# New stage orders for the four compute engines of a fused attention, feed-forward and RWKV kernel

### Which function is being tuned?

```python
x = x + attention(layernorm(x))   # 16 query heads, 4 key/value heads of 128; q and k
                                  # normalised per head and rotated; causal softmax
x = x + ffn(layernorm(x))         # w_down @ (silu(w_gate @ x) * (w_up @ x)), hidden 1024
x = x + rwkv(layernorm(x))        # time mix (key, receptance, value, output) and
                                  # channel mix (key, value, gate), own layernorms
x = x + ffn(layernorm(x))         # the same feed-forward weights again
```

### Which lines change?

All four lists are rewritten from beginning to end; no stage is added or dropped, and nothing else in the kernel differs, the loads included. The `warm` stages sum to the same counts. Some `first`, `second`, `rotate` and weight stages change hands between GpSimd and VectorE. Shown are the beginnings, and the stretch around the RWKV layer's first products.

```diff
 TENSOR_ORDER = stages_of("""
-    warm.11 turnx.0 warm.11 project.0.0 project.0.1 warm.7 turnx.1 project.0.2 project.1.0 warm.9 warm.2
-    turnq.0.0 warm.2 turnq.0.1 project.1.1 project.1.2 turnq.0.2 warm.5 warm.2 scores.0.0 scores.0.1 project.2.0
-    project.2.1 scores.0.2 turnp.0.0 turnq.1.0 turnq.1.1 turnq.1.2 project.2.2 sums.0.0 project.3.0 scores.1.0
-    turnp.0.1 turnp.0.2 scores.1.1 project.3.1 scores.1.2 turnq.2.0 turnq.2.1 project.3.2 sums.0.1 turnq.2.2
...
-    down.1.5 proj.0.0 down.1.6 down.1.7 proj.0.1 proj.0.2 rturn.1.0 warm.4.1 warm.8.1 rout.0 proj.1.0 warm.4.1
-    rturn.0.1 proj.1.1 proj.1.2 key.0.0 key.0.1 key.0.2 rout.1 key.0.3 cr.0 val.0.0 rturn.1.1 val.0.1 val.0.2
...
+    warm.11 turnx.0 warm.11 project.0.0 turnx.1 project.0.1 warm.2 warm.7 warm.2 project.0.2 warm.2 project.1.0
+    warm.9 turnq.0.0 turnq.0.1 project.1.1 turnq.0.2 project.1.2 warm.5 scores.0.0 scores.0.1 project.2.0
+    project.2.1 scores.0.2 turnp.0.0 turnq.1.0 turnq.1.1 project.2.2 turnq.1.2 sums.0.0 project.3.0 scores.1.0
+    turnp.0.1 turnp.0.2 scores.1.1 project.3.1 turnq.2.0 scores.1.2 turnq.2.1 project.3.2 turnq.2.2 sums.0.1
...
+    down.1.6 down.1.7 proj.0.1 proj.0.2 rturn.1.0 warm.8.1 rout.0 warm.4.1 proj.1.0 rturn.0.1 warm.4.1 proj.1.1
+    proj.1.2 key.0.0 key.0.1 key.0.2 rout.1 cr.0 key.0.3 val.0.0 rturn.1.1 val.0.1 val.0.2 val.0.3 key.1.0
+    key.1.1 key.1.2 key.1.3 fturn.2 val.1.0 cr.1 up.2.0 up.2.1 up.2.2 val.1.1 down.2.0 val.1.2 val.1.3 down.2.1
...
 """)
 SCALAR_ORDER = stages_of("""
-    wgsum.0.1 wghi.0.0 xhi.0 wghi.0.1 wghi.1.0 square.0.0 wohi.0 square.0.1 normalise.0.0 xhi.1 normalise.0.1
-    wohi.1 square.0.2 wghi.1.1 vhi.0 square.1.0 fwhi.0 fwhi.1 normalise.0.2 normalise.1.0 fwhi.2 qhi.0.0
-    square.1.1 qhi.0.1 square.1.2 qhi.0.2 vhi.1 fwhi.3 normalise.1.1 wghi.2.0 normalise.1.2 exps.0.0 square.2.0
-    exps.0.1 square.2.1 phi.0.0 normalise.2.0 qhi.1.0 qhi.1.1 normalise.2.1 qhi.1.2 exps.0.2 square.2.2 ohi.0.0
...
+    wgsum.0.1 xhi.0 wghi.0.0 wghi.0.1 wghi.1.0 square.0.0 wohi.0 square.0.1 xhi.1 normalise.0.0 wohi.1
+    normalise.0.1 square.0.2 fwhi.0 vhi.0 fwhi.1 square.1.0 normalise.0.2 fwhi.2 qhi.0.0 qhi.0.1 normalise.1.0
+    square.1.1 qhi.0.2 fwhi.3 square.1.2 wghi.1.1 vhi.1 normalise.1.1 wghi.2.0 normalise.1.2 exps.0.0 square.2.0
+    exps.0.1 square.2.1 phi.0.0 normalise.2.0 qhi.1.0 qhi.1.1 normalise.2.1 exps.0.2 qhi.1.2 square.2.2 ohi.0.0
...
 """)
 GPSIMD_ORDER = stages_of("""
-    lnroot.0 wglo.0.1 lnroot.1 power.0.0 power.0.1 first.0.0 first.0.1 power.0.2 power.1.0 power.1.1 power.1.2
-    first.1.1 second.1.1 power.2.0 power.2.1 second.2.0 wglo.2.0 power.2.2 second.2.1 first.2.1 power.3.0
-    power.3.1 rotate.2.2 second.3.1 power.3.2 first.3.0 first.3.1 power.4.0 rotate.3.0 rotate.3.2 power.4.1
-    wglo.3.0 wglo.3.1 first.4.0 power.4.2 rotate.4.0 power.5.0 first.4.1 rotate.4.2 power.5.1 power.5.2 fwlo.0
-    second.5.1 power.6.0 power.6.1 first.6.1 second.6.0 power.6.2 fwlo.2 rotate.6.0 power.7.0 power.7.1
-    second.6.2 rotate.6.2 first.7.1 power.7.2 second.7.1 first.7.2 second.7.2 rotate.7.1 rotate.7.2 froot.0
-    rwlo.1 hlo.0.2 hlo.0.3 froot.1 hlo.0.7 rroot.0.0 rroot.0.1 rroot.1.0 mixlo.1.0 yroot.0 mixlo.1.2 rroot.1.1
...
+    lnroot.0 lnroot.1 wglo.0.1 power.0.0 power.0.1 first.0.0 power.0.2 power.1.0 rotate.0.2 power.1.1 power.1.2
+    first.1.1 power.2.0 power.2.1 first.2.0 second.2.0 power.2.2 second.2.1 second.2.2 power.3.0 power.3.1
+    rotate.2.2 second.3.0 power.3.2 power.4.0 rotate.3.1 first.4.0 rotate.3.2 power.4.1 power.4.2 second.4.1
+    power.5.0 power.5.1 second.5.0 fwlo.4 power.5.2 power.6.0 second.5.2 first.5.1 power.6.1 rotate.5.2
+    power.6.2 power.7.0 power.7.1 power.7.2 wolo.3 first.7.1 rotate.7.0 rotate.7.1 froot.0 rwlo.3 hlo.0.2
+    hlo.0.1 hlo.0.4 froot.1 hlo.0.5 hlo.0.7 hlo.1.1 rroot.0.0 rroot.0.1 rroot.1.0 rroot.1.1 mixlo.1.0 yroot.0
...
 """)
 VECTOR_ORDER = stages_of("""
-    lnstat.0 wgsum.0.0 lnx.0 wgcen.0.0 lnstat.1 wgcen.0.1 wglo.0.0 wgsum.1.0 wgsum.1.1 xlo.0 wgcen.1.0 scaled
-    lnx.1 tables.0 tables.1 wgcen.1.1 second.0.0 xlo.1 wglo.1.0 wgsum.2.0 wgsum.2.1 vlo.0 rotate.0.0 second.0.1
-    rotate.0.1 wgcen.2.0 fwlo.1 second.0.2 second.1.0 first.0.2 qlo.0.0 rotate.0.2 first.1.0 qlo.0.1 qlo.0.2
-    vlo.1 wglo.1.1 wgcen.2.1 maxima.0.0 rotate.1.0 maxima.0.1 first.1.2 rinv.0.0 rotate.1.1 norm.0.0 second.1.2
-    wolo.0 plo.0.0 rotate.1.2 maxima.0.2 qlo.1.0 first.2.0 wgsum.3.0 qlo.1.1 rinv.0.1 qlo.1.2 rotate.2.0
...
-    rwlo.5 gate.1.0 rwlo.0 hlo.1.0 fadd.0 gate.1.1 rstat.0 hlo.1.1 gate.1.2 rwlo.6 gate.1.3 hlo.1.2 ryhat.0
-    gate.1.4 hlo.1.3 ry.0 diff.0.0 mix.0.0 gate.1.5 hlo.1.4 mixlo.0.0 hlo.1.5 gate.1.6 mix.0.1 hlo.1.6 mix.0.2
-    gate.1.7 mixlo.0.1 hlo.1.7 floor.0 mixlo.0.2 fadd.1 rstat.1 gr.0 ryhat.1 ge.0 o.0 diff.1.0 orest.0 mix.1.0
...
+    lnstat.0 wgsum.0.0 wgcen.0.0 lnx.0 lnstat.1 wgcen.0.1 wglo.0.0 wgsum.1.0 xlo.0 wgsum.1.1 wgcen.1.0 lnx.1
+    wgcen.1.1 scaled tables.0 tables.1 wgsum.2.0 xlo.1 wgcen.2.0 wglo.1.0 second.0.0 second.0.1 vlo.0 rotate.0.0
+    first.0.1 rotate.0.1 fwlo.1 first.0.2 second.0.2 qlo.0.0 qlo.0.1 wgsum.2.1 second.1.0 qlo.0.2 wgcen.2.1
+    first.1.0 wglo.1.1 vlo.1 maxima.0.0 maxima.0.1 second.1.1 rotate.1.0 wolo.0 rinv.0.0 norm.0.0 second.1.2
+    first.1.2 rotate.1.1 rotate.1.2 wgsum.3.0 maxima.0.2 plo.0.0 qlo.1.0 qlo.1.1 wglo.2.0 rinv.0.1 qlo.1.2
...
+    rwlo.4 fwlo.5 gate.0.3 hlo.0.3 gate.0.4 add.7 fstat.1 fxhat.1 gate.0.5 fxlo.1 gate.0.6 gate.0.7 hlo.0.6
+    rwlo.1 gate.1.0 gate.1.1 rwlo.5 hlo.1.0 fadd.0 rstat.0 gate.1.2 rwlo.6 hlo.1.2 ryhat.0 gate.1.3 gate.1.4
+    ry.0 hlo.1.3 diff.0.0 mix.0.0 hlo.1.4 gate.1.5 mix.0.1 mix.0.2 gate.1.6 hlo.1.5 mixlo.0.0 gate.1.7 hlo.1.6
...
 """)
```

More of the change, by code:

```diff
@@ L95 @@
 TENSOR_ORDER = stages_of("""
-    warm.11 turnx.0 warm.11 project.0.0 project.0.1 warm.7 turnx.1 project.0.2 project.1.0 warm.9 warm.2
-    turnq.0.0 warm.2 turnq.0.1 project.1.1 project.1.2 turnq.0.2 warm.5 warm.2 scores.0.0 scores.0.1 project.2.0
-    project.2.1 scores.0.2 turnp.0.0 turnq.1.0 turnq.1.1 turnq.1.2 project.2.2 sums.0.0 project.3.0 scores.1.0
-    turnp.0.1 turnp.0.2 scores.1.1 project.3.1 scores.1.2 turnq.2.0 turnq.2.1 project.3.2 sums.0.1 turnq.2.2
-    project.4.0 turnp.1.0 scores.2.0 scores.2.1 turnp.1.1 turnp.1.2 out.0 project.4.1 scores.2.2 turnq.3.0
@@ L101 @@
[L101 to L110, removed]
@@ L111 @@
-    down.1.5 proj.0.0 down.1.6 down.1.7 proj.0.1 proj.0.2 rturn.1.0 warm.4.1 warm.8.1 rout.0 proj.1.0 warm.4.1
-    rturn.0.1 proj.1.1 proj.1.2 key.0.0 key.0.1 key.0.2 rout.1 key.0.3 cr.0 val.0.0 rturn.1.1 val.0.1 val.0.2
-    val.0.3 key.1.0 key.1.1 key.1.2 cr.1 fturn.2 key.1.3 val.1.0 up.2.0 up.2.1 up.2.2 val.1.1 up.2.3 down.2.0
-    down.2.1 up.2.4 val.1.2 val.1.3 down.2.2 up.2.5 down.2.3 up.2.6 down.2.4 fturn.3 up.2.7 down.2.5 down.2.6
-    up.3.0 up.3.1 up.3.2 down.2.7 up.3.3 down.3.0 down.3.1 up.3.4 down.3.2 up.3.5 up.3.6 down.3.3 up.3.7
@@ L116 @@
-    down.3.4 down.3.5 down.3.6 down.3.7
+    warm.11 turnx.0 warm.11 project.0.0 turnx.1 project.0.1 warm.2 warm.7 warm.2 project.0.2 warm.2 project.1.0
+    warm.9 turnq.0.0 turnq.0.1 project.1.1 turnq.0.2 project.1.2 warm.5 scores.0.0 scores.0.1 project.2.0
+    project.2.1 scores.0.2 turnp.0.0 turnq.1.0 turnq.1.1 project.2.2 turnq.1.2 sums.0.0 project.3.0 scores.1.0
+    turnp.0.1 turnp.0.2 scores.1.1 project.3.1 turnq.2.0 scores.1.2 turnq.2.1 project.3.2 turnq.2.2 sums.0.1
+    project.4.0 scores.2.0 out.0 turnp.1.0 turnp.1.1 turnp.1.2 project.4.1 turnq.3.0 scores.2.1 scores.2.2
@@ new lines @@
+    turnq.3.1 project.4.2 sums.1.0 turnq.3.2 sums.1.1 turnp.2.0 scores.3.0 project.5.0 scores.3.1 project.5.1
+    turnp.2.1 turnp.2.2 out.1 sums.2.0 scores.3.2 turnq.4.0 turnq.4.1 sums.2.1 turnq.4.2 project.5.2 project.6.0
+    scores.4.0 scores.4.1 turnp.3.0 project.6.1 turnp.3.1 turnp.3.2 out.2 scores.4.2 turnq.5.0 turnq.5.1
+    project.6.2 turnq.5.2 sums.3.0 sums.3.1 turnp.4.0 scores.5.0 turnp.4.1 project.7.0 turnp.4.2 scores.5.1
+    out.3 turnq.6.0 scores.5.2 sums.4.0 project.7.1 sums.4.1 project.7.2 turnq.6.1 turnq.6.2 turnp.5.0 out.4
@@ new lines @@
+    turnp.5.1 turnp.5.2 scores.6.0 sums.5.0 scores.6.1 sums.5.1 turnq.7.0 scores.6.2 turnq.7.1 turnq.7.2 out.5
+    turnp.6.0 turnp.6.1 turnp.6.2 scores.7.0 scores.7.1 fturn.0 sums.6.0 sums.6.1 up.0.0 scores.7.2 turnp.7.0
+    up.0.1 up.0.2 out.6 turnp.7.1 turnp.7.2 down.0.0 sums.7.0 up.0.3 sums.7.1 down.0.1 up.0.4 out.7 down.0.2
+    up.0.5 down.0.3 up.0.6 fturn.1 down.0.4 up.0.7 down.0.5 up.1.0 down.0.6 up.1.1 down.0.7 up.1.2 up.1.3
+    down.1.0 down.1.1 up.1.4 rturn.0.0 up.1.5 down.1.2 down.1.3 up.1.6 down.1.4 up.1.7 down.1.5 proj.0.0
@@ new lines @@
+    down.1.6 down.1.7 proj.0.1 proj.0.2 rturn.1.0 warm.8.1 rout.0 warm.4.1 proj.1.0 rturn.0.1 warm.4.1 proj.1.1
+    proj.1.2 key.0.0 key.0.1 key.0.2 rout.1 cr.0 key.0.3 val.0.0 rturn.1.1 val.0.1 val.0.2 val.0.3 key.1.0
+    key.1.1 key.1.2 key.1.3 fturn.2 val.1.0 cr.1 up.2.0 up.2.1 up.2.2 val.1.1 down.2.0 val.1.2 val.1.3 down.2.1
```

(73 more changed lines are left out.)

22 lines of the change are left out of this document (added).

### Where does the old version spend its time?

How to read it: one execution, slowest core, us unless ns; L and a number is a source line. 1 busy time by engine, 2 the same in 40 slices (tenths; PEclk the granted TensorE clock), 3 DMA queues, 4 the chain that set the end, 5 groups by cost and what they waited for, 6 DMA issues and landing times.

```text
span 276.5 us, 5495 instructions; the slowest of 8 cores (273.8 to 276.5 us)
## 1 busy us (share of the span) xinstructions
PE 260.4 (94%) x1921; PEld 234.7 (85%) x1921; DVE 214.5 (78%) x442; ACT 180.5 (65%) x593; POOL 115.8 (42%) x119
## 2 busy tenths in 40 slices
PE   6669999998999999999999999999769999999994
PEld 2256778888889899989989999999559999999994
DVE  1798999999986999699997777989899783445322
ACT  1539999996969879697777917457348533433331
...
PEclk9779999999999999999999999999999999999999
...
DMA packets 5290, 13.85 MB, mean 50 GB/s; under 512 B 656, under 2 KB 1936, under 8 KB 5264
## 3 DMA queue, kind: packets, MB, share of 16 engines
...
## 4 chain that ended last, share of the span: by engine, by line
PE 75%; DVE 10%; ACT 7%; issue 3%; DMA 2%; POOL 1%; SPq 0%; ACTq 0%
PE bank L204 63%; PE bank L607 5%; PE bank L634 4%; ACT sq L819 2%; DMA wg_raw<-w_group 2%; ACT qn L840 2%; DVE csum L991 1%; PE bank L565 1%; ACT probs L865 1%; DVE wg_lo L448 1%; DVE probs L1077 1%; PE bank L620 1%; PE bank L771 1%; ACT qT_hi L808 1%; DVE wg_raw L996 1%
## 5 line engine op out<-in xcount | busy, mean ns | idle before, releaser
L204 PE MATMUL bank<-xT_hi,fw_hi 128*128 128x256 f32 x128 | 36.2, 283 | 0.0
L204 PE MATMUL bank<-xT_lo,fw_hi 128*128 128x256 f32 x128 | 35.9, 280 | 0.0
L204 PE MATMUL bank<-xT_hi,fw_lo 128*128 128x256 f32 x128 | 35.9, 280 | 0.0
L865 ACT ACTIVATE probs<-bank,negmax 128x128 f32<-128x128 f32 (+1 forms) x64 | 28.4, 508 | 4.5 <-DVE negmax L1064 4.4
L879 ACT ACTIVATE f_h<-bank 128x256 f32<-128x256 f32 x32 | 12.2, 383 | 26.7 <-PE bank L204 24.3
L958 POOL TENSOR_TENSOR rstd<-ve,half 128x4 f32<-128x4 f32 (+1 forms) x24 | 28.0, 1169 | 1.9
L819 ACT ACTIVATE sq<-bank 128x128 bf16<-128x128 f32 x80 | 23.1, 362 | 7.2 <-PE bank L204 7.2
L1111 DVE TENSOR_TENSOR f_h<-f_h,bank 128x256 f32<-128x256 f32 x32 | 13.3, 417 | 18.4 <-ACT f_h L879 18.4
L204 PE MATMUL bank<-wg_hi,xT_hi 128*128 128x512 f32 (+1 forms) x64 | 23.4, 366 | 3.2 <-DVE xT_lo L1036 2.5
L840 ACT ACTIVATE qn<-bank,rstd 128x128 f32<-128x128 f32 x80 | 25.1, 448 | 0.5 <-DVE v_lo L1044 0.5
L204 PEld LDWEIGHTS bank<-xT_hi,fw_hi 128*128 128x128 f32 x128 | 24.1, 188 | 0.1
(11 more groups left out here) (170 smaller groups left out, 968.2 us busy)
## 6 DMA issues: line engine op xcount, KB each, us to landing
...
```

The lines of the kernel that those rows point to most:

```text
L204: mm = pe.matmul(out, lhs[a], rhs[b], start=first and n == 0, stop=last and n == 2, skip_group_check=True)
L865: a = act.activation(probs[:, u, h * keys:(h + 1) * keys], bank[:, h * keys:(h + 1) * keys], ACT.Exp, bias=negmax[:, r:r + 1], accum_out=r ...
```

### What were the times without the change?

| | |
|---|---|
| time, median of 3 runs | 277.83 us (277.5 to 278.25) |
| the profiled execution's own time | 278.27 us |
| its span, slowest core | 276.5 us (cores 273.8 to 276.5) |
| busy: TensorE matmul, weight load | 260.4 us, 234.7 us |
| busy: VectorE, ScalarE, GpSimd | 214.5, 180.5, 115.8 us |
| TensorE busy, 170 to 205 us | 32.39 of 35 us |

### Did it help?

Slower: a run takes 0.73% more time than it did.

The kernel with the new orders takes 280.39 us (280.1 to 280.42) against 278.04 us (277.5 to 278.5); the ratio is estimated at 1.0073, 95% interval 1.0052 to 1.0094. So it is slower, by 1.0 to 2.4 us. Executions in which some cores ran at a much lower clock than the others are left out of all comparisons; of the experiment with the early silu alone, one execution remains.

What follows compares the result with a forecast made beforehand. ScalarE and VectorE were taken to bound the kernel until about 70 us, TensorE from 110 to 140 us. Gains of 0.2 + 1.1 us less about 0.4 us, near 0.9 us, gave 276.9 us, between 274.8 and 279.2.

Steps and rivals of the forecast that it cites:

- The start would win about 0.9 us: Before 70 us: 0.2 + 1.1 us won, about 0.4 us given back, near 0.9 us.
- the two gains that were added up: At the start: 0.2 us from an earlier first projection on TensorE, 1.1 us from filling VectorE's wait for ScalarE's first normalisation.
- The 1.1 us that VectorE waited for the first normalisation: VectorE's hole at the start; weight sums and the second sequence's low part were to fill it, winning about 1 us.
- The first projection, reckoned 0.2 us sooner: TensorE's project.0.0, waiting 2.5 us for the transposed input's low part, would be released 0.2 us sooner by GpSimd's weight remainder.
- the second sequence's cast, whose earlier place was booked as a cost: On ScalarE xhi.1 now precedes normalise.0.0 (0.67 us), counted within the about 0.4 us given back.
- VectorE's wait of 1.7 us before the second input's statistics: At the start: said to stay, because lnstat.1 still stands ahead of wgcen.0.1.
- TensorE is full from 110 to 140 us and no order can shorten that: TensorE at full clock there; gain must come before 70 us or from its few holes after 170 us.
- For the later stages, no net change: Stages behind the start were assumed to add no net change to the time.
- The strongest other side: Longer first 70 us and new TensorE holes, 1 to 2 us, about 279.2 us; slower by over 0.3% had chance 0.26.

Runs made afterwards that it cites:

- the experiment with the early silu alone: The kernel before with one stage moved, silu.0.0 directly behind exps.7.0 on ScalarE: 279.49 us, one execution.

### Why was the prediction wrong?

The forecast was 276.9 us, faster, from a sum for the first 70 us and no net change behind it. Measured were 280.4 us and, again, 279.1 us, against 278.0 us: slower.

- **The start would win about 0.9 us.** The size came out, but largely by luck. TensorE led by 1.0 us at the first scores and by 1.5 us at 70 us (0.8 and 1.2 us when measured again), but neither of the two gains that were added up won it. The 1.1 us that VectorE waited for the first normalisation stood only on the slowest core of the kernel before. There TensorE had waited 2.51 us for the first projection (0 to 1.90 us on the other cores), the granted clock was 0.50, its 1.2 GHz level, for 3.4 us behind that wait, and the projection took 2.93 us. On the other seven cores it took 1.64 to 1.70 us, and there was no such wait of VectorE to fill. The first projection, reckoned 0.2 us sooner, came 0.03 us sooner in the mean of the cores, and 0.08 us later when measured again. What the traces show instead: the second sequence's cast, whose earlier place was booked as a cost, comes 1.0 us sooner (0.8 us), and from 12.5 to 75 us VectorE waits 0.5 to 1.6 us per core where it waited 1.4 to 2.5 us. Which moves make the lead was not taken apart. VectorE's wait of 1.7 us before the second input's statistics, said to stay, is no fixed amount: over the cores it is 0 to 4.6 us before and 0 to 1.4 us after.
- **TensorE is full from 110 to 140 us and no order can shorten that.** Right: the lead was 1.5 us at 70 us and 1.6 us at 140 us.
- **For the later stages, no net change.** This step failed, and it is the main cause of the outcome. The new orders lose 2.3 to 3.4 us, by core, where the last attention step hands over to the first feed-forward: TensorE's stretch from the sums of step 6 to the fifth up stage takes 16.2 us in the old orders, on all cores, and 18.5 to 19.6 us in the new. With the new orders kept for the attention part and the old ones from that handover on, the stretch took 16.2 us again and the kernel 276.3 us, 0.9938 times the kernel before: the start's gain is real and can be kept, and the handover is what turned it into a loss.
- **What in the handover.** Three things, which together make up the 2.3 to 3.4 us. First, the new order has the third up stage ahead of an output projection on TensorE and, to serve it, the first silu between two exps on ScalarE. Each change of function costs ScalarE a table load of 1.28 us, three here instead of one. In the old orders the early silu alone lengthened the stretch by 0.85 us; in the new ones, silu, gate and up stage put back together shortened it by 1.0 us (277.9 us, level with the kernel before). With only silu and gate put back it got worse (280.86 us), since TensorE then waited 2.54 us for the gate. Second, on the cores where the RWKV weights land late, their casts, moved ahead of the feed-forward's first cast, add 0.7 to 1.2 us; the slowest core, which sets the time, was one of these in every profile of the new handover. Third, on all cores TensorE takes 1.8 us instead of 0.7 from the first down stage to the sums of step 7, because VectorE forms the low part of the probabilities behind a gate that waits for its silu. With silu, gate and up stage put back this 1.1 us stayed. It is read from the traces; no run moved that gate alone.
- **The strongest other side, a longer start and holes in TensorE from a new pairing of up and down stages, at 279.2 us.** The size was near. The start did not get longer but shorter; holes opened, but only at the handover, and the silu and the weight casts made part of them. A pairing may have had its share, as an up stage that stood between the transposes and the first down stage now comes behind it.
- **The clock.** The first measurement's profile shows a granted clock of 0.81 on all eight cores, with TensorE full before it: for 15.1 us from 216 to 218 us on, on the four cores of one die, and for 3.7 to 4.7 us on the four of the other. There the lag grew by another 0.9 us (mean of cores). In each of the four executions of that measurement some core of the first die has a mean granted clock of 0.975 to 0.977; in the seven of the later one, which was 1.3 us faster, none is under 0.985, and its profile has no such stretch. No row of the kernel before shows this. The Trainium skill, "TensorE: Matmul & The Clock Gate", section "Seeing it yourself", tells of a peak-current limit that takes a whole die to 13/16. The level (0.8125) and all four cores of a die agree with it, though no run shows that it is this limit. The Trainium skill's page also has the limit last as long as the load; here the stretch ended after 15.1 us, and TensorE was still full on all cores (10.00 of 10 us from 240 to 250 us).

The Trainium skill's rule to batch activations by table set ("ScalarE: Activation LUTs", section "Table sets: the hidden batching unit") would have pointed at the silu between the exps. The trace agrees with the rule, with three loads in place of one; the price on TensorE's stretch was 0.85 us for two loads in the old orders, as part of their 2.57 us was hidden in a wait. The Trainium skill's figure for the load ("ScalarE: Activation LUTs", section "What ACT_TABLE_LOAD costs"), 1283 ns, is the trace's; its further 1380 ns of draining is not seen here: the load starts 0.11 us after the last exp ends, and the silu 0.01 us after the load.
